# Score operands laid out by group, score products split by parity, values loaded in four parts

**Trace summary.** One profiled execution on the slowest core, in us unless ns is written; L12 is line 12 of the kernel. 1 busy time (PEld: TensorE's weight loads), 2 busy tenths in 40 slices (PEclk: granted clock), 3 DMA queues, 4 the chain that ended last, 5 costly groups with the idle time before them and its releaser, 6 DMA issues.

```text
span 1469.6 us, 43511 instructions; the slowest of 8 cores (1460.7 to 1469.6 us)
## 1 busy us (share of the span) xinstructions
PE 1378.1 (94%) x15363; PEld 965.6 (66%) x15363; DVE 834.4 (57%) x1374; ACT 707.3 (48%) x1258; POOL 858.0 (58%) x558
## 2 busy tenths in 40 slices
PE   3489999999999999999999999999987789999998
PEld 2367777777777777777777777777764445555444
DVE  4256666666665666766666666666678423333333
ACT  2245566656565566566566555555533222222221
POOL 8345666656656656666556555565541256666665
PEclk9689999999999999999999999999998799999999
DMA  9946787777787877877777745444346799999997
GB/s 165 162 116 130 166 190 172 172 174 173 165 181 165 188 168 167 191 170 172 178 168 168 171 136 150 125 139 117 102 132 183 265 241 187 184 183 184 185 170 131
DMA packets 295388, 245.72 MB, mean 167 GB/s; under 512 B 223086, under 2 KB 228206, under 8 KB 295184
## 3 DMA queue, kind: packets, MB, share of 16 engines
q1 hardware_dynamic: 195824, 170.04, 40.3%
q0 software_dynamic: 96992, 72.90, 34.6%
q10 hardware_dynamic: 2368, 0.01, 0.1%
HBM read 133.01 MB, written 121.14 MB: 173 GB/s over the span
## 4 chain that ended last, share of the span: by engine, by line
PE 70%; DVE 12%; issue 7%; DMA 5%; ACT 3%; POOL 1%; DVEq 0%; ACTq 0%; SPq 0%; POOLq 0%
PE DB L527 13%; PE SB L600 10%; PE DB L583 8%; PE DB L766 8%; PE SB L766 5%; PE AVB L630 4%; PE DB L538 4%; PE DB L562 4%; PE TB L509 3%; DVE VST L985 3%; PE AVB L766 2%; DMA WupV<-Wup 2%; ACT xnT L803 2%; PE DB L572 2%; DVE NM L964 2%
## 5 line engine op out<-in xcount | busy, mean ns | idle before, releaser
L283 POOL TENSOR_TENSOR P<-P,R 128x512 bf16<-128x512 bf16 x128 | 134.3, 1049 | 450.4 <-DVE R L975 450.4
L527 PE MATMUL DB<-xnT,WqS 128*128 128x256 bf16 x2048 | 247.0, 275 | 9.4 <-DMA WqS<-Wq 6.8
L583 PE MATMUL DB<-WoutS,OST 128*128 128x512 bf16 x1024 | 248.9, 387 | 1.3 <-ACT OST L853 0.8
L527 PEld LDWEIGHTS DB<-xnT,WqS 128*128 128x128 bf16 x2048 | 196.5, 99 | 36.1 <-issue 12.8
L600 PE MATMUL SB<-Kx,Qx 68*64 68x64 bf16 x2048 | 204.7, 370 | 0.0
L600 PEld LDWEIGHTS SB<-Kx,Qx 68*64 68x64 bf16 x2048 | 179.3, 267 | 24.5 <-issue 16.1
L949 DVE TENSOR_TENSOR Qx<-DB,bqc 128x512 bf16<-128x512 f32 x128 | 88.5, 691 | 167.2 <-PE DB L527 166.7
L583 PEld LDWEIGHTS DB<-WoutS,OST 128*128 128x128 bf16 x1024 | 99.0, 100 | 112.2 <-issue 10.8
L289 POOL TENSOR_TENSOR X<-X,XN 128x1024 f32<-128x1024 f32 x64 | 166.7, 2604 | 0.0
L366 POOL DMA_INDIRECT out<-Rr,idx x71 | 113.1, 1593 | 91.1 <-DVE Rr L1152 49.9
L277 POOL TENSOR_TENSOR LO<-XN,HI 128x1024 bf16<-128x1024 f32 x64 | 146.2, 2285 | 22.4 <-ACT HI L797 22.1
(11 more groups left out here) (144 smaller groups left out, 2174.1 us busy)
## 6 DMA issues: line engine op xcount, KB each, us to landing
X<-x SPq DMA_DIRECT2D x32, 1024.0 KB, 7.3
out<-X SPq DMA_DIRECT2D x64, 512.0 KB, 4.9
xh<-HI SPq DMA_DIRECT2D x64, 256.0 KB, 3.6
vrow<-VST SPq DMA_DIRECT2D x64, 256.0 KB, 3.3
V<-vrow SPq DMA_DIRECT2D x128, 128.0 KB, 3.7
WXS<-ew POOLq DMA_DIRECT2D x64, 256.0 KB, 5.3
WeT<-WXS SPq DMA_DIRECT2D x64, 256.0 KB, 4.4
WeS<-WeT SPq DMA_DIRECT2D x64, 256.0 KB
```

The lines of the kernel that those rows point to most:

```text
L283: g.tensor_tensor(p3, p3, r3, ALU.mult).then_inc(s_scl, 1)
L527: last = t.matmul(db[:, (c % 2)*TT:(c % 2)*TT+TT], WqS[:, kc*D+c*128:kc*D+(c+1)*128], xnT[i % 2][:, kc*TT:(kc+1)*TT], start=(kc == 0), sto ...
L583: last = t.matmul(db[:, :], OST[i % 2][:, c*TT+h*128:c*TT+(h+1)*128], WoutS[:, c*D+half*512:c*D+half*512+512], start=(c == 0), stop=(c == 7))
```

**Timings so far.**

| what | value |
|---|---|
| time, median of 3 runs | 1483.33 us (1474.88 to 1488.67) |
| profiled execution, its own time | 1471.24 us |
| span of its slowest core | 1469.6 us (cores: 1460.7 to 1469.6) |
| TensorE matmul busy | 1378.1 us (94%) |
| TensorE weight load busy (overlaps) | 965.6 us (66%) |
| VectorE / ScalarE / GpSimd busy | 834.4 / 707.3 / 858.0 us |
| mean granted TensorE clock of that core | 0.974 |
| DMA packets | 295388, of these 223086 under 512 B |
| HBM traffic | 173 GB/s over the span |

**Computes.**

```python
xn = layernorm(x)                       # x: 65536 tokens x 1024
q  = xn @ Wq + bq                       # 16 heads of 64
k, v = split((xn @ Wdown + bdown) @ Wup + bup)
q, k = rope(q), rope(k)
att = softmax(einsum('bthd,btgd->bthg', q, k) / 8)      # heads against heads, within one token
out = einsum('bthg,btgd->bthd', att, v) @ Wout + bout
ffn = xn + expert_w[argmax(xn @ gate_w.T)] @ xn          # one of 8 experts per token
result = x + out + ffn
```

**Modification.** The score operands get another order of columns. Queries were stored as (head pair, token of 4, group of 4 tokens), so the 64 columns of a group stood 64 elements apart; now they are stored as (parity of the head, group, head pair, token), so each parity's 32 columns of a group are adjacent. Keys get the same layout. The score matmul takes one parity of the query heads at a time: 32 query columns against 64 key columns, two matmuls where there was one, each into its own 32 output partitions. The order of keys within a group becomes (parity, head pair, token), so the mask rows follow it and v is laid out on the partitions by (head, token) instead of (token, head). The load of v is now four transfers of 16 partitions each in place of one of 64.

```diff
     def q_cols(b, grp):
-        return Qx[b][0:68, :].rearrange("p (x g) -> p g x", g=64)[:, grp]
+    def q_cols(b, par, grp):
+        return Qx[b][0:68, par*2048+grp*32:par*2048+grp*32+32]
     def k_cols(b, grp):
-        return Kx[b][0:68, :].rearrange("p (o c t g) -> p g t o c", o=2, c=8, t=4)[:, grp]
+        return Kx[b][0:68, :].rearrange("p (o g x) -> p g o x", o=2, g=64)[:, grp]
...
         g.affine_select(out=mkQ, in_=mkQ, compare_op=ALU.not_equal, fill=0.0,
-                        base=0, pattern=[[0, 8], [-1, 4], [0, 64]], channel_multiplier=1)
+                        base=0, pattern=[[0, 512], [-1, 4]], channel_multiplier=1)
         g.affine_select(out=mkK, in_=mkK, compare_op=ALU.not_equal, fill=1.0,
-                        base=0, pattern=[[0, 8], [-1, 4], [0, 64]], channel_multiplier=1).then_inc(s_mk, 1)
+                        base=0, pattern=[[0, 512], [-1, 4]], channel_multiplier=1).then_inc(s_mk, 1)
...
-                        sy.wait_ge(s_v8[h], 32*(i-1))
+                        sy.wait_ge(s_v8[h], 128*(i-1))
...
                     for o in range(2):
-                        sy.dma_start(V8[b][o][o*64:o*64+64, h*1024:(h+1)*1024].rearrange("p (g d) -> p g d", d=64),
-                                     v_d[b, h*128:(h+1)*128, :].rearrange(
-                                         "(g o t) (q d) -> o (t q) g d", o=2, t=4, d=64)[o]).then_inc(s_v8[h], 16)
+                        for t4 in range(4):
+                            sy.dma_start(V8[b][o][o*64+t4:o*64+64:4, h*1024:(h+1)*1024].rearrange("p (g d) -> p g d", d=64),
+                                         v_d[b, h*128:(h+1)*128, :].rearrange(
+                                             "(g o t) (q d) -> o t q g d", o=2, t=4, d=64)[o, t4]).then_inc(s_v8[h], 16)
...
-                t.wait_ge(s_v8[q//2], 32*(i+1))
+                t.wait_ge(s_v8[q//2], 128*(i+1))
...
                         grp = q*16 + blk*4 + a2*2 + o
-                        last = t.matmul(SB[n % 2][a2*64:a2*64+64, blk*128+o*64:blk*128+o*64+64],
-                                        q_cols(i % 2, grp), k_cols(i % 2, grp), start=True, stop=True)
+                        for par in range(2):
+                            rows = a2*64 + par*32
+                            last = t.matmul(SB[n % 2][rows:rows+32, blk*128+o*64:blk*128+o*64+64],
+                                            q_cols(i % 2, par, grp), k_cols(i % 2, grp), start=True, stop=True,
+                                            tile_position=(0, rows))
...
-                last = a.activation(Kx[i % 2][:, c*TT:(c+1)*TT].rearrange("p (t g) -> p t g", t=4),
-                                    DB[u % 3][:, (c % 2)*TT:(c % 2)*TT+TT].rearrange("p (g t) -> p t g", t=4),
+                last = a.activation(Kx[i % 2][:, 0:2048].rearrange("p (g c t) -> p c g t", c=8, t=4)[:, c],
+                                    DB[u % 3][:, (c % 2)*TT:(c % 2)*TT+TT].rearrange("p (g t) -> p g t", t=4),
                                     AF.Identity, bias=bk8[:, c:c+1], scale=0.125)
...
-            dst = Qx[i % 2][:, 0:2048].rearrange("p (c t g) -> p c t g", c=8, t=4)[:, 2*j:2*j+2]
-            src = DB[u % 3][:, :].rearrange("p (c g t) -> p c t g", c=2, t=4)
-            bias = bqc[:, 2*j:2*j+2].unsqueeze(2).unsqueeze(3).broadcast_to([128, 2, 4, 64])
+            dst = Qx[i % 2][:, 0:2048].rearrange("p (g c t) -> p c g t", c=8, t=4)[:, 2*j:2*j+2]
+            src = DB[u % 3][:, :].rearrange("p (c g t) -> p c g t", c=2, t=4)
+            bias = bqc[:, 2*j:2*j+2].unsqueeze(2).unsqueeze(3).broadcast_to([128, 2, 64, 4])
```

More of the change, by code:

```diff
@@ L213, in we_piece @@
         return m if k >= 3 and m < 64 else None
-    def q_cols(b, grp):
-        return Qx[b][0:68, :].rearrange("p (x g) -> p g x", g=64)[:, grp]
+    def q_cols(b, par, grp):
+        return Qx[b][0:68, par*2048+grp*32:par*2048+grp*32+32]
     def k_cols(b, grp):
-        return Kx[b][0:68, :].rearrange("p (o c t g) -> p g t o c", o=2, c=8, t=4)[:, grp]
+        return Kx[b][0:68, :].rearrange("p (o g x) -> p g o x", o=2, g=64)[:, grp]
     HR = [HI[1], LO[0]]
```

**Estimate beforehand.** TensorE was taken to set the pace. Cheaper score groups would save 79 us (116 if column groups overlap); about 10 us off for uncovered waits and handover groups left near 75 us, so 1408 us, range 1372 to 1438.

**Outcome.** Slower: a run takes 3.0% more time than it did.

The changed kernel takes 1522.36 us (median of 5 runs, 1519.09 to 1534.42); the kernel before, in 5 runs, 1475.53 us. The ratio is 1.0305, 95% interval 1.0241 to 1.0369: about 45 us slower, where 75 us faster was forecast.

What follows compares the result with a forecast made beforehand.

Steps and rivals of the forecast that it cites:

- score group: TensorE's score matmuls: 1.52 us falls to 0.9, or 0.61 if column groups overlap; 79 or 116 us saved over 128 groups.
- The strongest way to the other side: Score matmuls: 95 ns each whatever the layout, 1.52 us more per group, about 1678 us; chance of slower 0.04.
- The evacuations to the new layouts: Copies of q and k out of PSUM: stay near 691 ns (Q) and 484 ns (K), off the path.
- Four times as many value loads of a quarter the size move the same bytes: Value loads in each tile: same bytes moved, the last before 619.87 landing with several us to spare.
- The deduction of 10 us: Taken off the saving for VectorE and ScalarE waits uncovered by shorter slots, and for groups near the expert-stage handover.

**Why the prediction was wrong.**

**What was right.** The forecast was 1408 us, from a score group that would fall from 1.52 us of TensorE to 0.9 or 0.6 us. TensorE did set the pace of the kernel before (568.40 of 572 us busy), and the score group did get cheaper, more than was said: 32 matmuls now pass in 0.35 us, 11 ns each, where 16 took 1.52 us, 95 ns each. Over 128 groups that is 150 us of TensorE time. The strongest way to the other side that was named, a fixed 95 ns per matmul of 68 rows, was the wrong one. The evacuations to the new layouts cost the same 691 and 483 ns.

**The step that failed.** The prediction put the value load at nothing: "Four times as many value loads of a quarter the size move the same bytes", and the last would land with several us to spare. It counted bytes and landing, and not the time that the issuing sequencer spends. SyncE issues every such transfer in order, between waits. One of them held it 0.594 us (median of 512) in the changed kernel and 0.651 us (median of 128) at four times the size in the kernel before. With 16 in place of 4 per tile, the value loads took 9.5 us of SyncE's queue per tile by these medians and not 2.6 (10.7 and 3.0 in the tile looked at). In time they were, as forecast: they landed in 2.6 us (median), and no engine is seen to wait for them. What it left out was everything that stands behind them in the same queue: the next query move, key move and masks, for which TensorE came to wait 96.5 us.

**The main cause.** The additional 12 issues per tile in SyncE's queue cost the change its gain: with the value load put back to one transfer, and all else of the change kept, the kernel took 1424.63 us in place of 1522.36, and with only the value load split, and nothing else changed, the kernel before went from 1480.81 to 1520.1 us. The two losses are not made alike. In the changed kernel the value-load issues themselves stand on the path, 13% of the chain that ended last, 198 us. With the split alone in the kernel before they have 2% of it, and the loss is the later landing of the query move behind them: 6.0 us (median) in place of 3.6. The queue's own account of the first pair: 512 issues of 0.594 us are 304 us and 128 of 0.651 us are 83 us, so 221 us more of issuing, of which the queue took 118 us out of its waits for compute engines (157 us with one transfer, 39 us with four). That leaves 103 us, as much as the spans of the two profiled executions differ (1520.2 and 1416.9 us); its waits for transfers were nearly the same in both, 464 and 479 us. That bytes are not it shows in a run whose 16 loads moved a quarter of the data each: 1520.49 us, 580 ns per issue. The narrower shape of the transfers, 16 partitions in place of 64, came with the count in every run and was not separated from it. The Trainium skill, page "DMA: Bandwidth & Descriptors", section "Issuing engines are not separate DMA queues", says that the sequencer time of starting a transfer is usually small relative to the transfer. Here no single issue is large (0.594 us against 2.6 us to landing), but the landings overlap, since the next issue starts some 0.6 us behind the last, and the issues do not, so their sum counts: 9.5 us in a tile of about 37 us. The Trainium skill, page "DMA: Bandwidth & Descriptors", section "Rules for kernel authors", advises to coalesce small transfers; going back from 32 KB to 128 KB agrees: 98 us less.

**How an idle-looking queue came to set the pace.** In the kernel before, SyncE's queue waited 366 us in all for results of compute engines, 11.4 us per tile; in the changed kernel 39 us. Its slack went three ways. First, 7 to 8 us per tile into the issues. Second, into TensorE's own gain: four groups that are 1.17 us shorter take 4.7 us from the tile in which the queue has to get round. Third, into later landing. The slack had lain among the three weight stores and had spaced the large transfers. Without it the token load (1 MB), three weight stores (768 KB, up to 921 us) and the query move go out within 3 us, and the query move lands after 7.4 us in place of 3.6 (medians). Behind it come, each waiting for the last, the key move, the key mask and the scores. The queue's total wait for this move rose from 78.2 to 181.2 us. Either of the first two ways alone raises it: to 153.7 us with one value transfer and the rest of the change kept, to 141.0 us with the split alone. That it is the spacing shows in the tiles behind the last weight store, from 930 us on: in the version with one value transfer the query move goes out 9 to 10 us behind the 1 MB token load (two tiles) and lands in 3.6 us (median), in the changed kernel it goes out 0.7 to 1.0 us behind the same load and lands in 7.1 us. Halving the token load of the changed kernel brought the landing over all tiles to 5.6 us and the time to 1480.69 us, with all 16 issues in place.

**What the wait then did to TensorE.** In one tile of the changed kernel TensorE stood 4.35 us for the key masks. The 16 matmuls of 256 columns right after it took 3.39 us from first start to the next operation, 0.83 ns per column, at a granted clock of 0.50, which is the 1.2 GHz level; undisturbed ones take 1.75 us, 0.43 ns per column, the 2.4 GHz level. The granted clock between 128 and 700 us fell from 1.00 to 0.92. The low clock follows the waits: with one value transfer, the same score matmuls and the same layouts, the mean clock was back at 0.96. It lengthens the work behind a wait, 1.6 us in this case; how much of the 98 us is its share was not taken apart.

**Why a better value load would still not have given 150 us.** With one value transfer the gain was 56 us of the 150 that TensorE saved. Two transfers per half gave the same (1425.11 us), so a little more issue time no longer mattered there. What remains, beside TensorE itself, is the sequence query move, query mask, key move, key mask, scores: in one tile of that run it took 15.3 us from issue to scores, with the query move alone 8.5 us. Halving the token load in that version brought 1395.99 us, 29 us less by medians and 32 us by ratios. The deduction of 10 us that the prediction made for uncovered waits named VectorE and ScalarE, and was too small: the uncovered wait was also on transfers, 28.4 us for the key masks alone in that version.

**What stays open.** Whether the score matmuls got cheap by their dense operands or by the split into 32-column parts was not taken apart; both came together in every run. The Trainium skill, page "TensorEngine Tiling (Array Packing)", section "Key Properties", says that different tiles of the array can load weights and multiply in parallel; 11 ns for a matmul of 64 columns, where 64 columns at the 0.43 ns of the dense products would take 28 ns, agrees with that overlap. Moving the query move to another queue, or ahead of the large transfers, was not tried, nor were 16 value loads per tile that each cover 64 partitions.

**What to carry to other kernels.**

A change that splits a transfer is charged per issue to the engine that issues it, in program order; here 0.45 to 0.65 us each, at 8 KB as at 128 KB. So multiply the issue time of a row by the new count and compare it with the time in which that queue waits for compute results, which is its slack. That comparison is needed but not enough: here it gives 7 to 8 us against 11.4 us per tile and would have let the split pass, yet the split alone, at under 5 us more per tile, took the kernel from 1480.81 to 1520.1 us. So ask also what the slack was keeping apart. When a change makes the bottleneck engine faster, look at every in-order queue that has to get round once per tile, since it loses slack even if nothing was added to it. And look at what goes out just ahead of a small transfer on the critical chain: here the query move landed in 3.6 us when 1 MB had gone out 9 us before it, in 7.1 us when 1 MB had gone out just before. What another order of issue would give was not tried.

**What the runs showed of the hardware.**

The issue time of a transfer on SyncE hardly followed its size: 128 KB onto 64 partitions took a median 0.651 us, 32 KB onto every fourth partition 0.594 us, 8 KB onto the same partitions 0.580 us, 64 KB onto 32 adjacent partitions 0.488 us, but 32 KB onto 16 adjacent partitions 0.448 us. The 256 KB query move landed in a median 3.6 us in the kernel before and 7.4 us in the changed one, where up to 1 MB and three transfers of 256 KB were issued in the 3 us ahead of it; 1 MB alone did as much when it went out 0.7 us ahead (7.1 us), and nothing of the kind when it went out 9 us ahead (3.6 us). Thirty-two score matmuls of 68 rows, 32 weight columns and 64 moving columns, placed in turn in the four column groups, passed in 0.35 us; sixteen with 64 weight columns, read with a stride of 64 elements, had taken 1.52 us.
